# A selective-scan block and a routed feed-forward on one core: a state ring addressed by the pair's number within its step, and three ScalarE operations moved ahead of others

## The chip, the cores and the metric

One core of a Trainium2 chip runs the whole program in one launch. It has five engines: TensorE (PE in the profile; its weight loads are PEld), VectorE (DVE), ScalarE (ACT), GpSimd (POOL) and SyncE (SP), which here only issues transfers. Each engine runs its own instruction list in order, and they meet at semaphores. The metric is the device time of one execution in microseconds (us). All data is float32.

## The reference

Four sequences x (1024 positions, 1024 channels) with a context (1024 positions, 512 channels) go through a state-space layer and then a layer of routed experts. Cut to what matters:

```python
x = x + ssm(ctx, layernorm(x))       # z of the layer is the normalised x
x = x + ffn(layernorm(x))

def ssm(ctx, z):                      # DI=1024 channels e, N=16 states n, DC=4 taps
    u = silu(causal_conv4(in_proj_w @ ctx) + conv_b)
    dt_lo, B, C = split(x_proj_w @ u)            # 32, 16, 16 rows
    delta = softplus(dt_proj_w @ dt_lo + dt_b)
    # for each channel e, state n, over positions t:
    #   h[t] = exp(delta[t]*A[e,n]) * h[t-1] + delta[t]*u[t]*B[n,t]
    #   y[t] = sum_n h[t]*C[n,t]  + D[e]*u[t]
    return y * silu(z)

def ffn(v):                           # 8 experts, top 2 by a switch over the whole sequence
    gate, top = top_k(softmax(v.flat @ switch_w.T + switch_b), 2)
    o = sum_k gate_k * (gelu(v_heads @ w1[top_k] + b1) @ w2[top_k] + b2)
    return (v + o) @ w3.T + b3
```

The recurrence over t is one scan instruction of DVE for 128 channels, 512 positions and one state n.

## The kernel before

**Steps, pairs, slots.** A batch is cut into two halves of 512 positions and eight blocks of 128 channels, which gives 16 steps; g counts the steps over all four batches, 0 to 63. A step has 16 states n, taken as 8 pairs q; the instruction lists are written in slots, one slot for each pair, and each engine's function `slot(b, t)` writes what it does in slot q of step g. A fifth stretch of 240 slots is the tail, in which the feed-forward of the last batch runs. The feed-forward of batch b-1 is spread over the slots of batch b by a fixed table (`Schedule`).

**One pair through the engines.** ACT makes dA = exp(delta*A) for the two states (line 1189; a ring of 4, so a dA waits for the scan four states earlier). The product du*B comes either from DVE (`times_b`, line 1426) or, in batch 0 alone and there for the pairs 1, 2, 4, 5 and 6, from PE (line 891: the transposed du, duT, against a diagonal matrix of B). The product goes into one of three PSUM banks (two banks on pairs of DVE in later batches), so in batch 0 the product of state n waits for the scan of state n-3. DVE scans the two states (line 1450) into `h`. POOL multiplies both by C (line 812), in place in `h`. PE sums them over the states, transposed, into one PSUM bank, yT (`sum_pair`, line 905, eight matmuls), and counts `prod_summed`. Only then may `h` be written again.

**The ring.** `h` has three places for pairs (`RH`). The place is the pair's number over all steps, 8g+q, modulo 3. The scan of a pair therefore waits until the sum of the pair three earlier is done, across the border of two steps too.

**Order on PE.** `sum_pair(g, q-1)` is written in slot q. The sum of the last pair (7) of step g-1 is written in slot 0 of step g, behind what the table has there and, in batch 0, behind the products of the states 3 and 4 of step g. In slot 7 PE turns du for the next step (`turn_du`, line 872) behind the in_proj of a later step (line 843), and ahead of the sum of pair 6. In slot 2 `first_sum` adds D*u (uD, line 950) once DVE has read yT of the step before (line 1370).

**Order on ACT.** In slot 7: dA of the pair 7, then `copy_du` (line 1145) for the next step. In slot 0 of the next step: in the eighth step of each half (j = 7, g = 7, 15, 23, ...) the two copies of `split_rows` (lines 1127, 1128) which wait for x_proj on PE (line 855); then dA of pair 0, then in batch 0 `copy_duT` (line 1152, waits for `turn_du`), then uD (line 1195). In slot 1 (slot 2 where j = 7): dA of that pair, then `tap_one` (lines 1105/1106 or 1112/1115), the first tap of the convolution of the step nine later, on which DVE's three further taps (line 1288) build; the first of these stands ahead of that slot's first scan.

## Time and profile before

| what | value |
|---|---|
| median of 3 runs | 2518.03 us (2516.73 to 2518.56) |
| the profiled execution | 2518.56 us, its span 2516.8 us |
| DVE busy | 2157.6 us, 86% of the span |
| PE busy | 2025.6 us, 80% |
| ACT busy | 1545.5 us, 61% |
| POOL busy | 1444.6 us, 57% |
| mean granted clock of TensorE | 0.897 of full |

The span runs from the first to the last instruction; the profiled execution's own time holds 1.8 us more. Times of rows count from the span's start. The four batches of scans reach from 79 us to 2289 us; batch 0 (steps 0 to 15) ends at 562 us, and from then on there is only the tail. A row of the timeline gives start, length, engine, line, operation, output and inputs, and how many instructions it merges; in brackets stands how long the engine had been idle before it and on whom it waited. "issue" there means that the profile shows no releaser.

### The profile page before, as it was taken

What the parts mean: (1) busy time and instruction counts of PE and PEld (TensorE: products, weight loads), DVE (VectorE), ACT (ScalarE), POOL (GpSimd) and SP (SyncE); (2) the same over time, 40 slices, a digit from 0 to 9 for tenths busy, and PEclk for the clock granted to TensorE, in tenths of its full rate; (3) what the DMA queues carried; (4) which work ended last, traced back from release to release, by engine and by line L of the source; (5) the groups of instructions that cost most, each with busy time, mean ns of one, the idle gap of its engine ahead of it and who ended that gap; (6) DMA issues with size and microseconds to landing.
All of it is one profiled execution on the core that took longest, in us unless ns stands there. A gap on an engine that the chain in (4) does not pass through costs nothing.

```text
span 2516.8 us, 32784 instructions
## 1 busy us (share of the span) xinstructions
PE 2025.6 (80%) x10840; PEld 1205.0 (48%) x10840; DVE 2157.6 (86%) x2788; ACT 1545.5 (61%) x2237; POOL 1444.6 (57%) x990
## 2 busy tenths in 40 slices
PE   6797889976757897996757897897676897895899
PEld 2676676654433553544433454454443454453244
DVE  5899899979998899989999999998999899994210
ACT  2676566656658569645658658855677768852500
POOL 0687677767755556656756655664675566663000
PEclk9899999997878999997878998998787998997799
DMA  5312425564613744566632554565541264566411
GB/s 172 126 43 84 131 72 167 168 193 158 235 35 109 232 155 144 162 210 205 224 111 84 180 173 134 175 206 181 209 168 63 75 214 152 180 218 242 168 59 67
DMA packets 200186, 382.76 MB, mean 152 GB/s; under 512 B 31537, under 2 KB 97073, under 8 KB 200018
## 3 DMA queue, kind: packets, MB, share of 16 engines
q1 hardware_dynamic: 196848, 380.21, 46.0%
q8 instruction: 87, 1.43, 0.2%
q10 hardware_dynamic: 3170, 0.47, 0.1%
q14 instruction: 81, 0.66, 0.1%
HBM read 346.53 MB, written 34.08 MB: 151 GB/s over the span
## 4 chain that ended last, share of the span: by engine, by line
PE 41%; DVE 21%; issue 18%; ACT 13%; POOL 3%; DMA 2%; DVEq 0%; SPq 0%; ACTq 0%; POOLq 0%
PE dense L1078 13%; DVE h L1450 9%; PE dense L905 8%; PE dense L843 5%; ACT dA L1189 4%; DVE dense L1426 4%; PE dense L891 3%; POOL h L812 3%; DVE u L1288 2%; PE dense L855 2%; ACT L1156 2%; PE dense L1008 2%; PE dense L912 2%; ACT L1262 2%; PE dense L864 2%
## 5 line engine op out<-in xcount | busy, mean ns | idle before, releaser
L812 POOL TENSOR_TENSOR h<-h,Cb 128x1024 f32<-128x1024 f32 x512 | 1208.5, 2361 | 429.8 <-DVE h L1450 405.7
L1189 ACT ACTIVATE dA<-delta,Av 128x512 f32<-128x512 f32 x1024 | 705.4, 717 | 449.3 <-DVE h L1450 446.4
L905 PE MATMUL dense<-ident,h 128*128 128x128 f32 x4096 | 602.8, 298 | 179.0 <-POOL h L812 177.6
L905 PEld LDWEIGHTS dense<-ident,h 128*128 128x128 f32 x4096 | 518.4, 154 | 330.5 <-POOL h L812 240.0
L1450 DVE TENSOR_TENSOR_SCAN h<-dA,state,dense 128x512 f32<-128x512 f32 x512 | 628.4, 1267 | 30.5 <-issue 13.4
L1450 DVE TENSOR_TENSOR_SCAN h<-dA,dense 128x512 f32<-128x512 f32 x512 | 597.3, 1205 | 16.5 <-PE dense L905 8.0
L1426 DVE TENSOR_TENSOR dense<-dense,Bb 128x512 f32<-128x512 f32 x864 | 551.9, 685 | 1.6
L1078 PE MATMUL dense<-w3h,xT 128*128 128x512 f32 x832 | 388.9, 601 | 0.0
L806 POOL COPY state<-h 128x2 f32<-128x2 f32 x256 | 47.6, 186 | 356.1 <-DVE h L1450 354.6
L891 PE MATMUL dense<-Bb,duT 128*128 128x128 f32 x1280 | 181.0, 289 | 48.6 <-DVE h L1450 40.6
L1078 PEld LDWEIGHTS dense<-w3h,xT 128*128 128x128 f32 x832 | 148.6, 194 | 129.0 <-issue 129.0
L843 PE MATMUL dense<-ctxs,win 128*128 128x512 f32 x432 | 209.1, 629 | 1.2 <-ACT dtw L1128 0.7
L891 PEld LDWEIGHTS dense<-Bb,duT 128*128 128x128 f32 x1280 | 160.6, 198 | 80.3 <-issue 74.3
L864 PE MATMUL dense<-dtaug,dtw 33*128 33x512 f32 x128 | 91.3, 800 | 112.3 <-DVE u L1288 110.6
L1288 DVE SCALAR_TENSOR_TENSOR u<-dense,cw,u 128x511 f32<-128x511 f32 (+2 forms) x192 | 140.9, 734 | 41.9 <-ACT u L1106 22.7
L1156 ACT ACT_TABLE_LOAD x113 | 145.0, 1283 | 2.0
L1412 DVE TENSOR_TENSOR res<-dense,res 128x512 f32<-128x512 f32 x64 | 44.0, 687 | 118.1 <-PE dense L1078 117.9
L843 PEld LDWEIGHTS dense<-ctxs,win 128*128 128x128 f32 x432 | 84.2, 204 | 100.8 <-issue 100.8
L1008 PE MATMUL dense<-hs,w2s 128*64 128x512 f32 x224 | 74.7, 740 | 45.0 <-ACT hs L1262 44.2
L1055 PE MATMUL dense<-sww,row 128*32 128x256 f32 x1336 | 109.9, 413 | 1.2 <-ACT row L1230 1.0
L1145 ACT COPY dense<-du_s 128x512 f32<-128x512 f32 x64 | 37.6, 587 | 107.3 <-DVE dense L1426 107.3
L864 PEld LDWEIGHTS dense<-dtaug,dtw 33*128 33x128 f32 x128 | 23.1, 225 | 141.1 <-issue 140.9
(151 smaller groups left out, 2035.6 us busy)
## 6 DMA issues: line engine op xcount, KB each, us to landing
sww<-in_sw SPq DMA_DIRECT2D x170, 512.0 KB, 4.3
Cb<-bc_scratch SPq DMA_DIRECT2D x64, 512.0 KB, 5.7
Bb<-bc_scratch SPq DMA_DIRECT2D x54, 512.0 KB, 4.4
w3h<-in_sw SPq DMA_DIRECT2D x54, 512.0 KB, 8.5
w3h<-in_w3T SPq DMA_DIRECT2D x52, 512.0 KB, 5.1
row<-x_scratch SPq DMA_DIRECT2D x42, 512.0 KB, 4.9
xz<-in_x SPq DMA_DIRECT2D x64, 256.0 KB, 5.0
xt<-in_x SPq DMA_DIRECT2D x64, 256.0 KB, 4.1
```

The source lines that it names most:

```text
L812: e.tensor_tensor(h[:, s:s + 2, :], h[:, s:s + 2, :], Cb[:, 2 * q:2 * q + 2, :], ALU.mult).then_inc(prod_done, 1)
L843: mm = e.matmul(dense[:, bank, :], win[:, par, k, :], ctxs[:, k, :], start=(k == 0), stop=(k == DK - 1))
L864: e.matmul(dense[:, S, :], dtw[0:DR + 1, j * P:(j + 1) * P], dtaug[:], start=True, stop=True) \
L891: mm = e.matmul(dense[:, product_bank(g, n), k * P:(k + 1) * P], duT[:, g % 2, k, :], Bb[:, n, k * P:(k + 1) * P], start=True, stop=True)
L905: mm = e.matmul(yT[:, k, :], h[:, 2 * ((PAIRS * g + q) % RH) + i, k * P:(k + 1) * P], ident[:], is_transpose=True, start=False, stop=(q == ...
L1008: mm = e.matmul(dense[HD * i:HD * i + HD, bank, :], w2s[:], hs_of(b, hp)[:, i, :], start=True, stop=True)
L1078: mm = e.matmul(dense[:, bank, :], xT_of(b, uu)[:, d, k * P:(k + 1) * P], w3[:, d, :], start=False, stop=(d == J - 1), skip_group_check=True)
L1156: e.preload_act_table_set("natural_log_exp_and_others")
L1189: e.activation(dA[:, i % RA, :], delta[:, st % 2, :], ACT.Exp, scale=Av[:, j * N + n:j * N + n + 1]).then_inc(dA_done, 1)
L1288: i = e.scalar_tensor_tensor(out=u[:, G % UR, s:T], in0=dense[:, bank, 0:T - s], scalar=cw[:, j, k:k + 1], in1=u[:, G % UR, s:T], op0=ALU. ...
L1426: e.tensor_tensor(dense[:, product_bank(g, n), :], du[:], Bb[:, n, :], ALU.mult).then_inc(duB_done, 1)
L1450: e.tensor_tensor_scan(h[:, 2 * ((PAIRS * g + q) % RH) + n % 2, :], dA[:, (N * g + n) % RA, :], dense[:, product_bank(g, n), :], state[:, ...
```

## The change

Four edits, none of which adds or removes an operation.

1. The place in `h` becomes q modulo 3 in place of 8g+q modulo 3, on DVE, POOL and PE alike. Pairs 0 to 7 then take the places 0,1,2,0,1,2,0,1, and the next step begins at 0 again. The scans of pairs 3 to 7 wait as before for the sum three pairs earlier. Pair 0 now takes the place of pair 6 of the step before, and pair 1 that of pair 7, so their waits rise: pair 0 waits for the sum of pair 6 (before: pair 5), pair 1 for the sum of pair 7 (before: pair 6), pair 2 for the sum of pair 7 as before.
2. uD is computed ahead of the two dA of slot 0, not behind them.
3. `copy_duT` of step g+1 stands in slot 7 of step g, right behind `copy_du`, not in slot 0 of step g+1 behind two dA and, where j = 7, behind `split_rows`.
4. `tap_one` stands ahead of that slot's two dA, not behind them.

```diff
--- before.py
+++ after.py
@@ -799,7 +799,7 @@
                     e.tensor_tensor(xt[:], szT[:], xt[:], ALU.add).then_inc(x1_done, 1)
                 if b < NB:
                     th, j = divmod(st, J)
-                    s = 2 * ((PAIRS * g + q) % RH)
+                    s = 2 * (q % RH)
                     e.wait_ge(h_done, 1 + N * g + 2 * q + 2)
                     if th == 0:
 
@@ -902,7 +902,7 @@
                 e.wait_ge(prod_done, 1 + 1 + PAIRS * g + q + 1)
                 for i in (0, 1):
                     for k in range(TB):
-                        mm = e.matmul(yT[:, k, :], h[:, 2 * ((PAIRS * g + q) % RH) + i, k * P:(k + 1) * P], ident[:],
+                        mm = e.matmul(yT[:, k, :], h[:, 2 * (q % RH) + i, k * P:(k + 1) * P], ident[:],
                                       is_transpose=True, start=False, stop=(q == PAIRS - 1 and i == 1),
                                       skip_group_check=True)
                 mm.then_inc(prod_summed, 1)
@@ -1177,9 +1177,15 @@
                 G = g - 1 + AHEAD
                 if b < NB and late(b, t, 0) and st % J == J - 1 and c + 1 < NB * TH:
                     split_rows(c + 1)
+                if b < NB and late(b, t, conv_slot(st)) and G < ALL:
+                    e.wait_ge(du_s_done, 1 + g)
+                    tap_one(G, S, *chunk_block(G))
                 if b < NB:
                     th, j = divmod(st, J)
                     if q == 0:
+
+                        e.wait_ge(prod_summed, 1 + PAIRS * g + 1)
+                        e.activation(uD[:], u[:, g % UR, :], ACT.Copy, scale=Dv[:, j:j + 1]).then_inc(uD_done, 1)
 
                         e.wait_ge(evac[S], 1 + (last_step(b, st, "v") if g else FIRST_S + 1))
                     for n in (2 * q, 2 * q + 1):
@@ -1188,14 +1194,6 @@
                             e.wait_ge(h_done, 1 + i - RA + 1)
                         e.activation(dA[:, i % RA, :], delta[:, st % 2, :], ACT.Exp,
                                      scale=Av[:, j * N + n:j * N + n + 1]).then_inc(dA_done, 1)
-                    if q == 0:
-                        if g and g < STEPS:
-                            copy_duT(g)
-                        e.wait_ge(prod_summed, 1 + PAIRS * g + 1)
-                        e.activation(uD[:], u[:, g % UR, :], ACT.Copy, scale=Dv[:, j:j + 1]).then_inc(uD_done, 1)
-                    if late(b, t, conv_slot(st)) and G < ALL:
-                        e.wait_ge(du_s_done, 1 + g)
-                        tap_one(G, S, *chunk_block(G))
                     if q == 3:
 
                         if st == 0:
@@ -1205,6 +1203,8 @@
                             .then_inc(zn_done, 1)
                     if q == SLOTS - 1 and g + 1 < ALL:
                         copy_du(g + 1)
+                        if g + 1 < STEPS:
+                            copy_duT(g + 1)
                     if q == 4 and g + 1 < ALL:
                         e.wait_ge(du_s_done, 1 + g)
                         softplus_a(g + 1, (st + 1) % 2)
@@ -1444,10 +1444,10 @@
                     if n % 2 == 0:
 
 
-                        e.wait_ge(prod_summed, 1 + PAIRS + PAIRS * g + q - RH + 1)
+                        e.wait_ge(prod_summed, 1 + PAIRS + PAIRS * g + (q - RH + 1 if q >= RH else min(q - 1, 0)))
                     if th:
                         e.wait_ge(saved, 1 + PAIRS * (J * (b + 1)))
-                    e.tensor_tensor_scan(h[:, 2 * ((PAIRS * g + q) % RH) + n % 2, :], dA[:, (N * g + n) % RA, :], dense[:, product_bank(g, n), :],
+                    e.tensor_tensor_scan(h[:, 2 * (q % RH) + n % 2, :], dA[:, (N * g + n) % RA, :], dense[:, product_bank(g, n), :],
                                          state[:, j * N + n:j * N + n + 1] if th else 0.0, ALU.mult, ALU.add) \
                         .then_inc(h_done, 1)
                     if conv:
```

The lists of PE, DVE and POOL keep their order. On ACT, between two steps of batch 0 (L1145 copies du, L1152 duT, L1195 or after L1188 is uD, L1189 or after L1195 is dA, L1112 and L1115 are `tap_one`, L1156 loads a table), there stood:

```order
L1156 ACT_TABLE_LOAD
L1189 ACTIVATE dA<-delta,Av 128x512 x2
L1145 COPY dense<-du_s 128x512
L1189 ACTIVATE dA<-delta,Av 128x512 x2
L1152 COPY duT<-dense 128x512
L1195 ACTIVATE uD<-u,Dv 128x512
L1189 ACTIVATE dA<-delta,Av 128x512 x2
L1112 ACTIVATE u<-dense,edge,cw 128x1 x3
L1115 ACTIVATE u<-dense,cb,cw 128x509
```

and now stands:

```order
75 L1195 ACTIVATE dA<-delta,Av 128x512 x2
76 L1145 COPY dense<-du_s 128x512
77 L1152 COPY duT<-dense 128x512
78 L1188 ACTIVATE uD<-u,Dv 128x512
79 L1195 ACTIVATE dA<-delta,Av 128x512 x2
80 L1112 ACTIVATE u<-dense,edge,cw 128x1 x3
81 L1115 ACTIVATE u<-dense,cb,cw 128x509
82 L1195 ACTIVATE dA<-delta,Av 128x512 x6
```

The copy of duT and uD moved from behind the dA of pair 0 to ahead of it, and `tap_one` from behind the dA of pair 1 to ahead of it. In a step with j = 7 of a later batch (L1127 and L1128 are `split_rows`) ACT had:

```order
515 L1145 COPY dense<-du_s 128x512
516 L1127 COPY dtaug<-dense 32x512
517 L1128 COPY dtw<-dense 32x512
518 L1189 ACTIVATE dA<-delta,Av 128x512 x2
519 L1195 ACTIVATE uD<-u,Dv 128x512
520 L1189 ACTIVATE dA<-delta,Av 128x512 x4
521 L1105 COPY halo<-dense 128x3
```

and has:

```order
493 L1145 COPY dense<-du_s 128x512
494 L1127 COPY dtaug<-dense 32x512
495 L1128 COPY dtw<-dense 32x512
496 L1188 ACTIVATE uD<-u,Dv 128x512
497 L1195 ACTIVATE dA<-delta,Av 128x512 x4
498 L1105 COPY halo<-dense 128x3
```

uD moved in between `split_rows` and the dA of pair 0. PE's list in slots 7 and 0 of batch 0 is the same before and after (L843 in_proj, L905 the sums of pairs 5, 6 and at the end 7, L872 `turn_du`, L891 the products of the states 2, 3 and 4):

```order
198 L843 MATMUL dense<-ctxs,win 128x512 x4
199 L905 MATMUL dense<-ident,h 128x128 x8
200 L872 MATMUL dense<-ident,du_s 128x128 x4
201 L905 MATMUL dense<-ident,h 128x128 x8
202 L891 MATMUL dense<-Bb,duT 128x128 x12
203 L905 MATMUL dense<-ident,h 128x128 x8
```

Nothing moved there, but DVE's scan of pair 1 now waits for the last of these rows.

## Rows read from the trace of the kernel before

**Rows 1.** Stretches, batch 0 and the later ones: length; PE, PEld, DVE, ACT, POOL; clock.
```profile
100.00:562.00 462.00, 398.49 (x2799) 311.83 (x2797) 412.48 (x473) 305.54 (x462) 337.31 (x222) 0.97 0.38 117
562.00:2288.00 1726.00, 1364.59 (x7018) 773.83 (x7018) 1639.48 (x2121) 1157.92 (x1647) 1078.78 (x729) 0.88 0.49 161
```

**Rows 2.** Waits of DVE, 100 to 562 us: total us, times, longest.
```profile
DVE u L1288 <- ACT u L1106: 5.6, 4, 1.8
DVE u L1288 <- ACT u L1115: 4.4, 4, 1.1
```

**Rows 3.** Timeline from the end of step 8 to the second pair of step 9.
```profile
343.28 0.60 PE L872 MATMUL dense<-ident,du_s 128*128 128x128 f32 x4
...
343.92 0.59 ACT L1152 COPY duT<-dense 128x512 f32<-128x512 f32 x1 [0.76 <-PE dense L872]
344.40 0.72 ACT L1195 ACTIVATE uD<-u,Dv 128x512 f32<-128x512 f32 x1
344.66 2.44 DVE L1450 TENSOR_TENSOR_SCAN h<-dA,state,dense 128x512 f32<-128x512 f32 x2
345.02 1.32 ACT L1189 ACTIVATE dA<-delta,Av 128x512 f32<-128x512 f32 x2
346.07 2.30 PE L891 MATMUL dense<-Bb,duT 128*128 128x128 f32 x16 [0.36 <-DVE h L1450]
347.78 1.27 DVE L1450 TENSOR_TENSOR_SCAN h<-dA,state,dense 128x512 f32<-128x512 f32 x1
348.21 1.04 PE L905 MATMUL dense<-ident,h 128*128 128x128 f32 x8
```

**Rows 4.** Timeline of step 4, then of step 5 (from 215.09), DVE and PE.
```profile
183.40 0.60 PE L872 MATMUL dense<-ident,du_s 128*128 128x128 f32 x4
...
184.47 2.32 DVE L1450 TENSOR_TENSOR_SCAN h<-dA,dense 128x512 f32<-128x512 f32 x2
...
188.56 1.21 DVE L1450 TENSOR_TENSOR_SCAN h<-dA,dense 128x512 f32<-128x512 f32 x1
...
215.09 2.33 DVE L1450 TENSOR_TENSOR_SCAN h<-dA,dense 128x512 f32<-128x512 f32 x2
...
217.98 1.21 DVE L1450 TENSOR_TENSOR_SCAN h<-dA,dense 128x512 f32<-128x512 f32 x1
```

**Rows 5.** Timeline of step 7 (j = 7).
```profile
274.00 0.58 ACT L1127 COPY dtaug<-dense 32x512 f32<-32x512 f32 x1 [5.65 <-PE dense L855]
276.12 4.67 DVE L1450 TENSOR_TENSOR_SCAN h<-dA,dense 128x512 f32<-128x512 f32 x4 [3.35 <-ACT dA L1189]
284.55 0.69 DVE L1370 TENSOR_TENSOR szT<-dense,szT 128x512 f32<-128x512 f32 x1 [3.76 <-PE dense L905]
```

**Rows 6.** Timeline of step 8.
```profile
319.84 3.75 PE L891 MATMUL dense<-Bb,duT 128*128 128x128 f32 x16 [4.27 <-DVE h L1450]
321.42 1.27 DVE L1450 TENSOR_TENSOR_SCAN h<-dA,state,dense 128x512 f32<-128x512 f32 x1
...
323.38 1.92 PE L905 MATMUL dense<-ident,h 128*128 128x128 f32 x8
...
325.40 0.69 DVE L1370 TENSOR_TENSOR szT<-dense,szT 128x512 f32<-128x512 f32 x1 [0.24 <-PE dense L905]
```

**Rows 7.** Waits of DVE, 562 to 2288 us; then one stretch of it, columns as in rows 1.
```profile
DVE u L1288 <- ACT u L1115: 7.6, 7, 2.1
DVE u L1288 <- ACT u L1106: 3.9, 4, 1.0
...
1020.00:1110.00 90.00, 90.00 (x477) 47.60 (x476) 88.83 (x112) 50.41 (x72) 60.44 (x36) 0.99 0.63 199
```

**Rows 8.** Timeline at the starts of steps 29 and 31.
```profile
1041.54 2.44 DVE L1450 TENSOR_TENSOR_SCAN h<-dA,state,dense 128x512 f32<-128x512 f32 x2
1042.97 1.09 PE L905 MATMUL dense<-ident,h 128*128 128x128 f32 x8
...
1115.05 2.45 DVE L1450 TENSOR_TENSOR_SCAN h<-dA,state,dense 128x512 f32<-128x512 f32 x2 [5.87 <-issue]
```

## The prediction, made before the changed kernel ran

> **What bounds the kernel now.** I read the busy times by stretch first: DVE is busy 412 of 462 us in batch 0 and 1639 of 1726 us in batches 1 to 3, PE 398 and 1365, at a granted clock of 0.97 and 0.88 [rows 1]. So DVE sets the pace of the scans, PE is close behind it, and any new wait of DVE is paid unless a wait that DVE already has swallows it. Second, DVE's waits. The only ones that the edits can remove are those of its taps (line 1288) on `tap_one`: 5.6 and 4.4 us in batch 0 [rows 2], 7.6 and 3.9 us later [rows 7], 21.5 us in all. Third, the timeline at the border of two steps, since all four edits act there.
>
> **Edit 1, the ring.** Pair 0 now waits for the sum of pair 6, pair 1 for that of pair 7. In step 9 [rows 3] the scans of pair 0 run from 344.66 to 347.10 and pair 1 starts at 347.78, behind a tap. The sum of pair 7 ends at 348.21 + 1.04 = 349.25, 1.47 later. That is structural. In batch 0 PE has the products of the states 3 and 4 ahead of that sum (the row of 346.07), and the product of state 4 needs the bank that the scan of state 1 frees. So the chain is: end of the scan of state 1, a product (about 1.1 us), the sum (1.04 us), then pair 1: 349.25 - 347.10 = 2.15 us, which shifts along with any delay of the scans. Passing the semaphore takes 0.1 us (a sum ends at 323.38 + 1.92 = 325.30 and DVE starts at 325.40 [rows 6]). So pair 1 starts 2.24 us after pair 0 ends, and not after one tap, 0.68 us.
>
> **Edits 2 and 3, uD and duT on ACT.** In step 9 the dA of pair 0 is made before `copy_duT` starts at 343.92 [rows 3]. Afterwards it stands behind `copy_duT`, and that waits for `turn_du`, which PE ends at 343.28 + 0.60 = 343.88. From the same rows: duT starts 0.04 later, uD 0.48 after it (344.40), the next activation 0.62 after that (345.02), the first dA takes 0.72 (as uD does), and 0.1 passes. So pair 0 can't start before the end of `turn_du` + 1.95 us: 345.83 in place of 344.66, 1.17 us late. `turn_du` hangs, through in_proj on PE and the szT of ACT, on scans of the same step before, so this too is paid in each step anew. The sum of pair 6 ends about 344.76 and is hidden behind it.
>
> **Batch 0, step by step.** The same three rules on each step:
> - Step 9: pair 0 at 345.83, its end 348.27, pair 1 at 350.51 in place of 347.78: 2.7 us. Steps 10 to 13 come to the same 2.7 (in 11 to 13 the ACT term is up to 2.9, but it takes in a tap's wait of up to 1.8 [rows 2]). Five steps: 13.7.
> - Step 4 [rows 4]: `turn_du` ends at 184.00, pair 0 at 185.95 and not 184.47, its end 188.27, pair 1 at 190.51 and not 188.56: 1.95 us; its tap's wait of 1.1 us is gone and yet gains nothing, since the sum comes later than the tap. Steps 1 to 4: 7.8.
> - Steps 5 and 6 [rows 4]: DVE has other work ahead (layernorm statistics), so the ACT term is hidden; 217.42 + 2.24 = 219.66 against 217.98: 1.7 each, 3.4.
> - Step 7 [rows 5]: `split_rows` now begins not at 274.00 but behind duT at about 275.1, uD comes between it and dA, so pair 0 starts at 277.7 and not 276.12. In_proj waits for `split_rows`' bank, so the sum of pair 7 shifts from 284.45 to about 285.4. DVE already waits 3.76 us for that sum at line 1370, but had done the scans of pair 1 before; now they come behind it: 285.45 + 2.33 = 287.8 against 284.55, 3.3. Step 15 is alike, 3.2.
> - Step 8 [rows 6]: the sum of pair 7 ends at 323.38 + 1.92 = 325.30; DVE's work from pair 1 at 321.42 to 325.40 - 0.24 = 325.16, 3.74 us, now comes behind it: line 1370 at 325.40 + 3.74 in place of 325.40.
> - Step 14: 1.6.
>
> Together 36.6 us. Without edits 2 and 3 the same sum gives 26.7 (the sums of pair 6 then decide pair 0, 0.1 to 1.9 us late), so the ACT order carries 10 of it.
>
> The only early start that edit 3 could give is the first PE product, which waits on duT; but in a usual step `copy_duT` waits for `turn_du` anyhow (it is idle 0.76 us before it [rows 3]), so it is nothing in 13 steps of 15. In steps 7 and 15 duT comes 2 us earlier, and the next product still needs the scan of state 0: nothing.
>
> **Batches 1 to 3.** DVE makes all products there, 1.27 us more between pair 0 and pair 1, and PE has no product ahead of the sum. I compared the end of each sum of pair 6 and 7 with the start of the pair that will wait for it, over 48 steps. In 27 steps neither is late by over 0.1 us. A late one is swallowed where DVE later waits for PE anyway. In step 29 it is 2.52 us (1042.97 + 1.09 against 1041.54 [rows 8]), but PE is never idle from 1020 to 1110 us (90.00 of 90.00 [rows 7]), and at step 31 DVE waits 5.87 us for a dA behind x_proj on that same PE [rows 8]: DVE then only waits earlier. Steps 24 to 26, 29, 30, 40 to 42, 45 and 46 are of this kind. The other eleven (1.6 us in steps 31 and 47, 1.0 and 1.2 in 19 and 51, 0.2 to 0.8 in seven more) come to 8.6 us with 0.3 left of the ten. uD ahead of dA costs only where DVE already waits for that dA, in the five steps with j = 7, 0.7 us each, in two of which the sum hides it: 2.2. Edit 4 gains the tap waits, of which I take 10.8 of 11.5, since `tap_one` overtakes two dA, 1.33 us, and the waits are 0.5 to 2.1. Sum: 8.6 + 2.2 - 10.8 = 0. Its bounds: +25 if none of the late sums is swallowed (26.6 in all), uD costs all of 3.6 and half the taps' gain is lost; -9 if all are swallowed.
>
> **Sum.** The profiled execution took 2518.56 us (span 2516.8), 0.5 above the median of the three runs. 2518.6 + 36.6 + 0 = 2555.2 against it, 2555 against the median: 1.5% slower.
>
> **TensorE's clock.** In step 8 PE had been idle for 4.27 us, and then eight matmuls of a sum took 1.92 us instead of 1.04 [rows 6]: the lower of its two levels, 1.2 GHz. The new waits make PE wait for DVE as well: after the sum of pair 7 it now waits for the scan of state 2, some 1.3 us, three times less than the idle time in step 8. So I take no change of level. In bounds: nothing, or in each of 15 steps a product and a sum at half speed on the path, 2 x 0.88 us, 26 us.
>
> The Trainium skill, TensorE: Matmul & The Clock Gate, section "Part 1: The HAM clock gate", says that the throttled state is the default and that activity releases it; it speaks against a change that adds waits on both sides. By it the sum would be 2555 if these short waits leave PE busy enough, 2581 if not; this trace agrees that a long idle stretch is followed by half speed.
>
> **Rivals.**
> - The ACT term isn't paid (chance 0.15): if duT's chain has slack that the added ring waits create, PE reaching `turn_du` earlier relative to DVE, only the ring's 26.7 remain in batch 0: 2545, and down to 2538 where later waits of DVE swallow some of it. For it: PE still has idle time in batch 0, 63 us [rows 1]. Against: it is idle there since it waits for scans, so it shifts with them.
> - More than forecast (0.10): the clock's 26 us or unabsorbed waits of batches 1 to 3, 2568 to 2581. For it: PE's 90 us without a gap were found in one stretch, and the clock of the later batches is 0.88 on the mean [rows 1]. Against: the waits added there are a third of the idle time that led to half speed.
> - Faster (0.04): edit 4 gives its 21.5 us and duT's copy some 4 us in steps 7 and 15, and PE, relieved of waits for duT, gets the sum of pair 7 done before DVE asks: 2518.6 - 21.5 - 4 = 2493. It would need that sum 1.5 us earlier in a usual step of batch 0. Against: state 4's product stands ahead of it and can't start before state 1 is scanned.
> - No difference that can be told (0.03): the waits cost 21 us and the taps give back as much, or the ring's places turn out not to bind: 2518.
>
> The forecast itself has 0.68, and by its own bounds 2546 to 2566. Range 2538 to 2572. What a measurement here can tell from no change is about 0.2% (5 us). Faster 0.04, same 0.03, slower 0.93.
>
> **What would show it.** In the changed profile DVE's waits at line 1450 on PE's sums grow by 20 us or more, most of it once a step in steps 1 to 15; its waits there on dA grow by about 10 us; the tap waits at line 1288 fall to nearly none. Batch 0 is 34 to 39 us longer, batches 1 to 3 within 10 of before, the tail the same. The forecast is wrong if in a step like 9 pair 1 does not start 2.2 us after pair 0, if pair 0 starts on time although duT is copied ahead, or if the loss lies in the later batches.

## The result, and the profile after

| what | before | after |
|---|---|---|
| median | 2518.3 us (2516.7 to 2518.7, 4 runs) | 2559.3 us (2552.8 to 2564.0, 4 runs) |
| ratio, 95% interval | | 1.016 (1.0141 to 1.0178) |
| the profiled execution, its span | 2518.56, 2516.8 us | 2556.93, 2555.1 us |

The change makes the kernel 1.6% slower. The forecast was 2555, its range 2538 to 2572. Head of the page of the profile after:

```profile
span 2555.1 us, 32784 instructions
...
PE 2032.3 (80%) x10840; PEld 1210.5 (47%) x10840; DVE 2157.7 (84%) x2788; ACT 1543.7 (60%) x2237; POOL 1444.5 (57%) x990
```

No engine has more work: the instruction counts are those of before, and DVE is busy 2157.7 us, before it was 2157.6. PE is busy 6.7 us longer (2032.3 against 2025.6) with the same 10840 matmuls. What was added is waiting. The view of two stretches says where (length; PE, PEld, DVE, ACT, POOL with instructions; granted clock, DMA share, GB/s); they answer to those of [rows 1], batch 0 and then batches 1 to 3:

```profile
101.00:604.00 503.00, 407.52 (x2799) 317.01 (x2797) 413.69 (x474) 305.97 (x466) 338.01 (x222) 0.95 0.34 108
604.00:2328.00 1724.00, 1362.85 (x7018) 773.90 (x7018) 1638.42 (x2121) 1156.04 (x1644) 1077.97 (x729) 0.89 0.49 162
```

Batch 0 takes 503 us in place of 462, with DVE as busy as before (414 against 412); the three later batches take 2 us less. Measured scan by scan, batch 0 ends 41.4 us later than before and batch 3 39.9 us later; the tail is 1.6 us shorter. The clock of batch 0 is 0.95 where it was 0.97. The waits of DVE (in all us, times, longest), in the first stretch and, behind the dots, in the second:

```profile
DVE h L1450 <- PE dense L905: 44.1, 30, 7.2
DVE h L1450 <- ACT dA L1195: 30.8, 14, 7.3
...
DVE h L1450 <- PE dense L905: 28.9, 22, 3.8
DVE h L1450 <- ACT dA L1195: 17.8, 7, 6.0
...
DVE res L1412 <- PE dense L1078: 5.0, 3, 2.8
...
DVE u L1288 <- ACT u L1115: 0.9, 2, 0.7
```

In batch 0 the scans now wait 44.1 us for PE's sums (before 6.7) and 30.8 us for dA (before 9.3), and the two rows of the taps [rows 2] are gone. These two kinds grew by 58.9 us together, and 18.0 us of others went: 10.0 of the taps and 8.0 at line 1370. The difference, 40.9 us, is what batch 0 lost. In the later batches the scans' waits for sums rose from 7.5 to 28.9 us, and yet no time was lost: others shrank, those of line 1412 from 12.0 to 5.0 us, those of the taps [rows 7] from 11.5 to 0.9, those of line 1318 from 17.3 to 12.4.

The border of steps 8 and 9, the place of [rows 3], is the clearest picture of it (a row: start, length, engine, line, operation; in brackets the idle time before it and the releaser):

```profile
364.16 0.60 PE L872 MATMUL dense<-ident,du_s 128*128 128x128 f32 x4
...
364.80 0.59 ACT L1152 COPY duT<-dense 128x512 f32<-128x512 f32 x1 [2.02 <-PE dense L872]
365.28 0.72 ACT L1188 ACTIVATE uD<-u,Dv 128x512 f32<-128x512 f32 x1
...
365.90 1.32 ACT L1195 ACTIVATE dA<-delta,Av 128x512 f32<-128x512 f32 x2
366.70 2.45 DVE L1450 TENSOR_TENSOR_SCAN h<-dA,state,dense 128x512 f32<-128x512 f32 x2 [1.07 <-ACT dA L1195]
...
368.13 2.30 PE L891 MATMUL dense<-Bb,duT 128*128 128x128 f32 x16 [1.53 <-DVE h L1450]
369.07 0.72 DVE L1288 SCALAR_TENSOR_TENSOR u<-dense,cw,u 128x511 f32<-128x511 f32 x1
...
370.26 1.04 PE L905 MATMUL dense<-ident,h 128*128 128x128 f32 x8
371.51 1.28 DVE L1450 TENSOR_TENSOR_SCAN h<-dA,state,dense 128x512 f32<-128x512 f32 x1 [1.71 <-PE dense L905]
```

`turn_du` ends at 364.76 and pair 0 starts at 366.70, 1.94 us later (forecast 1.95). Pair 0 ends at 369.15. PE makes the products of the states 3 and 4, then the sum of pair 7, which ends at 371.30, 2.15 us behind the scan (forecast 2.15). Pair 1 starts at 371.51, 2.36 us behind pair 0 (forecast 2.24). Both shifts are there, in the sizes that were read from the trace of before. The row of 368.13 also shows PE's side: it stood still for 1.53 us, since DVE had waited first.

### The profile page after: what moved, and what is told of

Read it like the earlier page. It is cut to its first block, busy times and chain, and to the rows that moved or that the text cites. A ratio compares the mean times of both kernels' runs of the same rounds, so it can differ in the third digit from the quotient of the medians.

```text
span 2555.1 us, 32784 instructions
## 1 busy us (share of the span) xinstructions
PE 2032.3 (80%) x10840; PEld 1210.5 (47%) x10840; DVE 2157.7 (84%) x2788; ACT 1543.7 (60%) x2237; POOL 1444.5 (57%) x990
## 4 chain that ended last, share of the span: by engine, by line
PE 29%; DVE 18%; issue 15%; ACT 8%; POOL 5%; DMA 1%; SPq 0%; DVEq 0%; POOLq 0%; ACTq 0%
PE dense L1078 11%; DVE h L1450 8%; PE dense L905 6%; POOL h L812 4%; PE dense L843 4%; DVE dense L1426 3%; ACT dA L1195 2%; DVE u L1288 2%; PE dense L855 1%; ACT L1156 1%; PE dense L1008 1%; PE dense L998 1%; PE dense L1055 1%; ACT hs L1262 1%; PE dense L864 1%
## 5 line engine op out<-in xcount | busy, mean ns | idle before, releaser
L1195 ACT ACTIVATE dA<-delta,Av 128x512 f32<-128x512 f32 x1024 | 700.6, 717 | 473.5 <-DVE h L1450 471.3
L905 PE MATMUL dense<-ident,h 128*128 128x128 f32 x4096 | 603.2, 298 | 179.4 <-POOL h L812 178.1
L905 PEld LDWEIGHTS dense<-ident,h 128*128 128x128 f32 x4096 | 519.0, 155 | 329.9 <-POOL h L812 244.2
L891 PE MATMUL dense<-Bb,duT 128*128 128x128 f32 x1280 | 186.0, 292 | 77.3 <-DVE h L1450 72.7
L891 PEld LDWEIGHTS dense<-Bb,duT 128*128 128x128 f32 x1280 | 164.1, 201 | 111.6 <-issue 109.5
L843 PE MATMUL dense<-ctxs,win 128*128 128x512 f32 x432 | 210.6, 633 | 1.2 <-ACT dtw L1128 0.7
L843 PEld LDWEIGHTS dense<-ctxs,win 128*128 128x128 f32 x432 | 84.6, 205 | 101.7 <-issue 101.7
L1145 ACT COPY dense<-du_s 128x512 f32<-128x512 f32 x64 | 37.6, 587 | 110.9 <-DVE dense L1426 110.9
L1008 PE MATMUL dense<-hs,w2s 128*64 128x512 f32 x224 | 71.0, 705 | 40.9 <-ACT hs L1262 39.6
```

The source lines that it names most:

```text
L843: mm = e.matmul(dense[:, bank, :], win[:, par, k, :], ctxs[:, k, :], start=(k == 0), stop=(k == DK - 1))
L891: mm = e.matmul(dense[:, product_bank(g, n), k * P:(k + 1) * P], duT[:, g % 2, k, :], Bb[:, n, k * P:(k + 1) * P], start=True, stop=True)
L905: mm = e.matmul(yT[:, k, :], h[:, 2 * (q % RH) + i, k * P:(k + 1) * P], ident[:], is_transpose=True, start=False, stop=(q == PAIRS - 1 and ...
L1195: e.activation(dA[:, i % RA, :], delta[:, st % 2, :], ACT.Exp, scale=Av[:, j * N + n:j * N + n + 1]).then_inc(dA_done, 1)
```

## The experiments

Each time is a median with its lowest and highest run, beside runs of the kernel before on the same chip; "over before" is the difference of the two medians, and comparisons between kernels go by it. "Batch 0" is how much later the last scan of batch 0 ends in the profile than before, "all" the same for batch 3.

| kernel | edits | us | over before | ratio (95%) | batch 0 | all |
|---|---|---|---|---|---|---|
| after | 1 to 4 | 2559.3 (2552.8 to 2564.0) | +41.0 | 1.0160 (1.0141 to 1.0178) | +41.4 | +39.9 |
| after, again | 1 to 4 | 2557.5 (2553.1 to 2565.5) | +40.0 | 1.0156 (1.0142 to 1.0170) | +45.5 | +47.1 |
| ring only | 1 | 2556.5 (2555.1 to 2561.0) | +39.7 | 1.0166 (1.0149 to 1.0183) | +35.0 | +39.4 |
| ring and tap | 1, 4 | 2550.0 (2549.1 to 2551.3) | +34.3 | 1.0139 (1.0122 to 1.0156) | +37.0 | +35.0 |
| ACT only | 2 to 4 | 2508.2 (2502.3 to 2513.4) | -8.7 | 0.9967 (0.9955 to 0.9979) | +9.0 | -4.7 |
| uD only | 2 | 2513.4 (2508.2 to 2519.9) | -4.1 | 0.9987 (0.9974 to 0.9999) | -3.2 | -5.4 |
| duT only | 3 | 2527.9 (2527.4 to 2528.4) | +11.1 | 1.0045 (1.0029 to 1.0062) | +15.7 | +11.8 |
| tap only | 4 | 2493.6 (2487.3 to 2495.1) | -23.2 | 0.9912 (0.9895 to 0.9928) | -11.3 | -31.5 |
| sum first | 1 to 4, and PE's order | 2523.6 (2519.2 to 2526.7) | +7.9 | 1.003 (1.002 to 1.004) | +7.0 | +4.6 |
| ring, tap, sum first | 1, 4, and PE's order | 2511.3 (2505.9 to 2522.9) | -6.2 | 0.9981 (0.9969 to 0.9994) | -2.7 | -5.7 |
| kept busy | 1 to 4, and a fill on PE | 2554.1 (2549.6 to 2557.1) | +38.4 | 1.0152 (1.0135 to 1.0169) | +38.0 | +37.5 |
| kept busy in part | the same in fewer steps | 2555.7 (2552.5 to 2556.4) | +38.2 | 1.0149 (1.0135 to 1.0163) | +39.9 | +38.0 |
| tap and more | 4, PE's order, `split_rows` | 2485.3 (2484.3 to 2486.1) | -30.4 | 0.9881 (0.9865 to 0.9898) | -11.5 | -32.3 |

### The ring alone

```diff
-  s = 2 * ((PAIRS * g + q) % RH)
+  s = 2 * (q % RH)
...
-  e.wait_ge(prod_summed, 1 + PAIRS + PAIRS * g + q - RH + 1)
+  e.wait_ge(prod_summed, 1 + PAIRS + PAIRS * g + (q - RH + 1 if q >= RH else min(q - 1, 0)))
```

> The kernel before with edit 1 alone: the places of h go by the pair's number within its step, and the waits of pairs 0 and 1 are the later ones. Theory (both causes add, ring the larger): pair 1 in steps 1 to 15 waits for the sum of pair 7 behind a product, 26.7 us in batch 0 and about 9 in the later ones, so 2518 + 35 = 2553 (2546 to 2558); DVE's waits on the sums at the scans grow by 25 us or more, those on dA stay. Rival (ACT order is what costs, the sums are done in time once dA isn't late): 2518 to 2524. Rival (the ring is all of the loss): 2559.

2556.5 us: edit 1 alone costs 39.7 us, nearly all that the whole change costs. In batch 0 it is 35.0, where the working gave 26.7. The waits of DVE, 104 to 597 us:

```profile
DVE h L1450 <- PE dense L905: 53.5, 43, 7.0
DVE h L1450 <- ACT dA L1189: 11.9, 5, 5.6
```

The sums are the reason, in 43 waits: pair 0 waits for one too, where in the changed kernel the wait for dA covered that. Taken apart by the scans' starts, the pairs 0 and 1 of the 15 borders carry 10.0 and 26.4 us; inside the steps some is won in steps 7 and 15 and some lost in others, 2.8 in step 8, 1.7 in step 3 and 1.0 in step 10. Those three have more time at half clock than before (13.7 us against 6.8 in step 8, 6.8 against 3.4 in step 3, 3.4 against none in step 10).

### The three edits on ACT, together and one by one

ACT only is the three edits of ScalarE as shown ahead, with the ring of before. Tap only:

```diff
+                if b < NB and late(b, t, conv_slot(st)) and G < ALL:
+                    e.wait_ge(du_s_done, 1 + g)
+                    tap_one(G, S, *chunk_block(G))
                 if b < NB:
...
-                    if late(b, t, conv_slot(st)) and G < ALL:
-                        e.wait_ge(du_s_done, 1 + g)
-                        tap_one(G, S, *chunk_block(G))
```

duT only:

```diff
-                        if g and g < STEPS:
-                            copy_duT(g)
...
                         copy_du(g + 1)
+                        if g + 1 < STEPS:
+                            copy_duT(g + 1)
```

uD only:

```diff
                     if q == 0:
+                        e.wait_ge(prod_summed, 1 + PAIRS * g + 1)
+                        e.activation(uD[:], u[:, g % UR, :], ACT.Copy, scale=Dv[:, j:j + 1]).then_inc(uD_done, 1)
...
-                        e.wait_ge(prod_summed, 1 + PAIRS * g + 1)
-                        e.activation(uD[:], u[:, g % UR, :], ACT.Copy, scale=Dv[:, j:j + 1]).then_inc(uD_done, 1)
```

> The kernel before with edits 2, 3 and 4 and the old ring. Theory: in batch 0 the dA of pair 0 is late behind duT and uD, 20.7 us summed over the steps, of which the taps' 10 us come back; later +3.6 for uD and -10.8 for the taps: 2518 + 10.7 - 7.2 = 2522 (2516 to 2528). Rival (ACT order is the whole cause): 2550 to 2560. Rival (dA isn't late without the ring's waits): about 2500.

> The kernel before with edit 4 alone: the first tap of the convolution ahead of the two dA of its slot. Theory: DVE's tap waits, 21.5 us from 100 to 2288 us, nearly all go and nothing else is late: 2518 - 20 = 2498 (2494 to 2503). Rival (the dA behind the tap is late instead, so DVE waits at its scan): 2514 to 2520. Rival (PE sets the pace of the stretches where the taps wait): 2508 to 2512.

> The kernel before with edit 3 alone: duT copied in slot 7 behind du. Theory: ACT stands at the wait for turn_du ahead of two dA that it made before while waiting; dA, uD and the first tap of batch 0 all come 1.33 us (two dA) later in 10 steps, some 2 us in steps 7 and 15: 2518 + 15 to 17 = 2534 (2528 to 2540), all of it in batch 0. Rival (dA has slack enough, 1.9 to 2.1 us in most steps): 2518 to 2521. Rival (duT earlier helps PE): below 2515.

> The kernel before with edit 2 alone, uD ahead of the dA of pair 0. Theory (uD costs only in the seven steps with j = 7, where DVE already waits for that dA, 0.7 us each; elsewhere dA has 1.9 us of slack or more): before + 3.6 to 5, so 2520 to 2522. Rival (uD is hidden everywhere): within 1 us of before. Rival (uD pushes copy_duT and so PE's products in batch 0): + 8 or more.

- Tap only: 2493.6, expected 2498 (2494 to 2503). DVE's waits at line 1288 in batch 0 fall from 10.0 to 2.0 us, and the kernel gains 23 us (31.5 in the profiled execution, which was the shortest of its four). Pair 1 starts 1.2 us earlier in each of steps 1 to 4, 12 and 13, nearly the 1.33 us that two dA take on ACT, and 8.8 us earlier in all of batch 0. Not all of the 23 us need be the taps': the profiled execution has 443.7 us at half clock where the one of before has 518.8, and no run separates the two.
- duT only: 2527.9, expected 2534 (2528 to 2540). Its 15.7 in batch 0 came as expected. The miss is in the later batches, where no edit acts and 3.9 us were gained: steps 21 and 22 are 7.2 us shorter, with 17.1 us at half clock against 30.7, and they are 5.9 to 7.9 us shorter in nine of the thirteen profiles, whatever the edit.
- uD only: 2513.4, expected a loss of 3.6 to 5 us, and the medians show a gain of 4.1, just clear of no change by its interval. The loss that was expected is excluded; the size of the gain is not settled. In the kernel before ACT stands idle for 0.76 us ahead of `copy_duT` [rows 3]. With uD ahead of dA that work falls into the idle time: in the steps 9 and 10 of this run `copy_duT` starts right behind the dA, and `tap_one` comes some 0.6 us earlier. The taps' waits (line 1288, 1289 in this run) fall to 5.5 us, from 10.0. The larger gains, 3.2 us in step 1 and 1.3 to 1.5 in steps 3 and 4, stand where the half clock of before is missing (6.8, 3.4 and 3.4 us), so part of them is the clock's. In step 7, where uD does cost, pair 0 starts 0.6 us later, and the step is 2.0 us longer with 3.4 us more at half clock.
- ACT only: 2508.2, expected 2522 (2516 to 2528). Batch 0 came out at +9.0 against 10.7; the later batches gained 13.7 and not 7.

So with the old ring the three edits together gain 8.7 us, and duT's copy is the only one of them that costs. On top of the new ring the three gain nothing (+41.0 and +40.0 against +39.7): edit 4 is worth 5.4 us there (+34.3 against +39.7) and not 23, and edits 2 and 3 then cost 5.7 to 6.7 (+40.0 and +41.0 against +34.3).

### Ring and tap

The two diffs shown, 1 and 4 alone.

> The kernel before with edits 1 and 4, so the changed kernel without the moves of duT and uD. Theory (edits 2 and 3 cost on top of the ring, since dA of pair 0 is later than the sum of pair 6; the taps gain only in batches 1 to 3): edit 1 alone took 2556.5, so 2543 (2536 to 2548), and the moves of duT and uD are 12 to 20 us of the changed kernel's loss. Rival (the ring's waits hide duT and uD wholly): 2556 to 2560, like the changed kernel.

2550.0, seven over what was expected and outside its range. Since the sum of pair 7 decides when pair 1 starts, a first tap that is ready earlier gains nothing in the steps of batch 0: batch 0 ends 37.0 us late with it and 35.0 without, and pair 1 is late by 26.3 us in the 15 steps with it and by 26.4 without.

### PE's order: the sum of pair 7 ahead of the products

If the new wait costs what it does because two products stand ahead of that sum on PE, then moving the sum, and nothing else, takes the cost away. On top of the changed kernel the sum moves, in batch 0, ahead of all that stands before it in slot 0: the products of the states 3 and 4 and, in steps 7 and 15, in_proj.

```diff
+                    if q == 0 and g:
+                        sum_pair(g - 1, PAIRS - 1)
                     times_b_at(N * g + 2 * q + 3)
...
-                if late(b, t, 0):
+                if late(b, t, 0) and b:
                     sum_pair(g - 1, PAIRS - 1)
```

> The changed kernel with one move on PE: in batch 0 the sum of pair 7 stands in slot 0 ahead of the products of the states 3 and 4 and of in_proj, not behind them. Theory (pair 1 waits 2.24 us behind pair 0 only since a product that needs state 1's scan stands ahead of the sum): the sum is done before pair 0 ends, pair 1 starts 0.7 us after it, 1.5 us less in each of some 12 steps and 3.3 us less in steps 7 and 15: 2559 - 25 = 2534 (2528 to 2542). Rival (PE or POOL is simply late with the sum, whatever the order): 2553 to 2560. Rival (the half clock of TensorE is most of the ring's loss): 2548 to 2556.

2523.6, 7.9 over before where the changed kernel is 41.0 over it: 33 us are gone, 8 more than expected. DVE's waits, 104 to 569 us:

```profile
DVE h L1452 <- ACT dA L1197: 30.8, 15, 7.3
...
DVE h L1452 <- PE dense L905: 6.5, 15, 0.8
```

The wait for dA stays at 30.8 to the tenth, the one for sums falls from 44.1 to 6.5. Step 9 of it:

```profile
345.84 2.45 DVE L1452 TENSOR_TENSOR_SCAN h<-dA,state,dense 128x512 f32<-128x512 f32 x2 [1.07 <-ACT dA L1197]
...
346.07 1.09 PE L905 MATMUL dense<-ident,h 128*128 128x128 f32 x8 [0.34 <-POOL h L812]
...
347.26 2.30 PE L891 MATMUL dense<-Bb,duT 128*128 128x128 f32 x16
348.21 0.72 DVE L1290 SCALAR_TENSOR_TENSOR u<-dense,cw,u 128x511 f32<-128x511 f32 x1
...
348.85 1.27 DVE L1452 TENSOR_TENSOR_SCAN h<-dA,state,dense 128x512 f32<-128x512 f32 x1
```

The sum ends at 347.16, inside the scans of pair 0, and pair 1 follows one tap behind. Pair 0 keeps its 1.07 us for dA. Over the 15 steps pair 0 starts 20.7 us and pair 1 then -11.2 us later than before (21.1 and 25.7 in the changed kernel); ACT only, with the old ring, has 20.8 and -11.2. With the sum first the new ring costs nothing more at these starts, where the late dA covers the wait for the sum of pair 6. The two costs are thus separate, and the order on PE is the cause of the larger one.

> The kernel before with edits 1 and 4 and the sum of pair 7 first in slot 0 of batch 0 (so e5_ring_tap with one move on PE). Theory (with that sum done in time the ring's waits cost only the late sums of pair 6 in batch 0, 0.1 to 1.9 us, some 8 us, and those of batches 1 to 3, some 6 to 9): 2494 of edit 4 alone + 14 = 2508 (2502 to 2514), 42 below e5_ring_tap. Rival (the ring costs by more than that order): 2525 to 2550.

The same move on PE with edits 1 and 4 alone (the lines of both are shown above). 2511.3, inside the 2502 to 2514 expected, 6.2 under before where ring and tap is 34.3 over it. DVE's waits, 104 to 560 us:

```profile
DVE h L1452 <- PE dense L905: 18.3, 25, 2.1
```

The ring's price on top of the tap, 57.5 us between tap only and ring and tap, is then 17.0. Tap only lacks the move on PE, whose worth with the old ring was not measured by itself; "tap and more" has it beside the tap and one more edit, and its batch 0 ends as that of tap only does (-11.5 and -11.3). Half of that, 8.6 us, lies in batch 0 by the two profiles, where pair 0 still starts late for the sum of pair 6 (11.1 us in 15 steps); the rest lies in the later batches, where PE's order is as it was.

### TensorE's clock: PE kept busy in the new waits

Batch 0 came out 4.8 us longer than worked out, and its time at half clock rose from 34.9 to 51.7 us. Step 1 of the changed kernel, PE alone, then that stretch (columns as in the two stretches above), and behind it the same place in the kernel before:

```profile
108.10 1.04 PE L905 MATMUL dense<-ident,h 128*128 128x128 f32 x8
110.64 1.13 PE L891 MATMUL dense<-Bb,duT 128*128 128x128 f32 x8 [1.50 <-DVE h L1450]
113.55 1.12 PE L950 MATMUL dense<-ident,uD 128*128 128x128 f32 x4 [1.78 <-DVE szT L1370]
114.46 1.91 PE L905 MATMUL dense<-ident,h 128*128 128x128 f32 x8
...
105.00:131.00 26.00, 21.95 (x136) 18.77 (x135) 20.57 (x22) 17.16 (x27) 18.36 (x15) 0.80 0.14 42
```

```profile
107.62 1.13 PE L891 MATMUL dense<-Bb,duT 128*128 128x128 f32 x8 [0.70 <-DVE h L1450]
110.53 0.82 PE L950 MATMUL dense<-ident,uD 128*128 128x128 f32 x4 [1.78 <-DVE szT L1370]
111.14 1.91 PE L905 MATMUL dense<-ident,h 128*128 128x128 f32 x8
```

PE waits not once but twice, 1.50 and 1.78 us with 1.13 us of work between, and behind the second wait eight matmuls of a sum take 1.91 us, against 1.04 ahead of them: the lower of the two levels, 1.2 GHz. Only the first wait is longer than before (0.70 us); the second and the half speed behind it were there. Nor does the pair of waits decide by itself: steps 1 to 6 all have it, and the level fell at two of the six in this profile and at five in the second profile of the same kernel. To test whether more work in these waits keeps the clock up, sixteen transposes that nobody needs are put into these two waits, in steps 1 to 15 (and, in part, in the steps 1 to 5 of each half only):

```diff
+            def fill(g):
+                for k in range(8):
+                    e.transpose(dense[:, F0, (k % TB) * P:(k % TB + 1) * P], ident[:], ident[:])
...
                     if q == 2:
+                        if g:
+                            fill(g)
                         first_sum(g)
...
                 if late(b, t, 0):
                     sum_pair(g - 1, PAIRS - 1)
+                    if b == 0:
+                        fill(g)
```

> The changed kernel with 16 more transposes of the identity on PE in each of steps 1 to 15, into a PSUM bank that nobody reads then, where PE waits for scans (behind the sum of pair 7 and ahead of first_sum). In batch 0 the changed kernel has 52 us at half clock, the kernel before 35. Theory (the new waits of PE come in pairs, let the clock fall, and that is the 5 to 8 us by which the forecast of the ring was short): the granted clock from 100 to 600 us rises from 0.96 to 0.98 or more and the time falls by 4 to 9 us, 2551 to 2555. Rival (the half clock is not on the path): 2557 to 2561. Rival (the added work of 31 us itself gets in the way): above 2563.

```profile
110.35 1.13 PE L891 MATMUL dense<-Bb,duT 128*128 128x128 f32 x8 [0.63 <-DVE h L1459]
111.31 1.04 PE L957 MATMUL dense<-ident 128*128 128x128 f32 x8
113.26 0.66 PE L950 MATMUL dense<-ident,uD 128*128 128x128 f32 x4 [0.91 <-DVE szT L1379]
113.75 1.04 PE L905 MATMUL dense<-ident,h 128*128 128x128 f32 x8
...
105.00:131.00 26.00, 23.33 (x166) 19.24 (x166) 24.04 (x27) 17.72 (x28) 20.47 (x18) 1.00 0.14 42
```

With the fill both waits are shorter, the clock of the stretch is 1.00 and not 0.80, the sum takes 1.04 us, and step 1 is 3.7 us shorter than in the changed kernel. So a busier PE keeps the clock up here. On the whole it is worth little: the half-clock time of batch 0 goes from 51.7 to 36.0 us, batch 0 is 3.4 us shorter, and the steps 6, 8 and 15 are 1.4, 1.1 and 1.7 us longer, each with 2.5 to 3.4 us more at half clock. 38.4 over before against 41.0 and 40.0, with runs that overlap: the sign is likely, the size is not settled.

> The changed kernel itself once more, on the chip of the next three runs: 13 executions so far took 2553 to 2564 us, the kernel before 2513 to 2519. Theory (its time spreads since the new waits sit close to where TensorE's clock falls): again 2553 to 2564, the longer the lower the mean granted clock (0.895 to 0.904). Rival (chip or chance): no relation of time and clock.

The changed kernel once more. Its five executions took 2553.1 us at a mean granted clock of 0.903 to 2565.5 us at 0.895, much as expected. The profiled one was the longest, and the stretch of batch 0 reads:

```profile
104.00:608.00 504.00, 411.84 (x2777) 321.32 (x2776) 411.77 (x471) 304.41 (x463) 334.85 (x220) 0.94 0.34 108
```

The clock is 0.94 where the first profile had 0.95. Batch 0 ends 45.5 us late here and 41.4 there, with 70.7 and 51.7 us at half clock: 19 us more of it came with 4.1 us more time. With that rate the 16.8 us by which the changed kernel exceeds the one before are worth 3.6 us, an estimate from one pair of executions of the same program, where no edit can be the reason. The places differ from one execution to the next: step 1 has 10.2 us at half clock in the first profile and is 3.1 us longer than before, and 3.4 us and 0.4 us in the second.

> As e7_keep_busy, but the added transposes only in the ten steps of batch 0 with j = 1 to 5, where PE's waits are longest and its other work least; in steps 6 and 8 e7 lost 1.1 to 1.4 us each to the added work. Theory (the half clock costs 4 to 8 us): the changed kernel of the same chip less 3 to 7 us, and a narrower spread. Rival (it is not on the path): within 1.5 us of the changed kernel, or above.

2555.7 (2552.5 to 2556.4), and batch 0 1.5 us shorter than in the changed kernel's first profile, 5.6 shorter than in its second. By the medians the size stays open: 1.8 us less, where 3 to 7 were expected; the runs lie within 4 us of each other where those of the changed kernel lie within 12. The profile says more. The ten filled steps have no half clock at all and take 304.3 us from start to start; the two profiles of the changed kernel have 20.5 and 27.3 us at half clock there and take 310.8 and 311.7. That gain of 6.5 to 7.4 us is mostly lost again in steps 6 and 8, which have no fill in this run and are 1.9 and 3.4 us longer than in the first profile, with 6.8 and 13.7 us at half clock against none and 3.4. So it was not the added work that made these steps longer in the run before, as the expectation has it.

### A version that beats both

Tap only already does. On top of it come the sum first on PE, and `split_rows` behind the dA of pair 0, since in the steps with j = 7 those dA stand behind `split_rows`, which waits for x_proj (in [rows 5] ACT is idle 5.65 us for it and DVE 3.35):

```diff
-                if b < NB and late(b, t, 0) and st % J == J - 1 and c + 1 < NB * TH:
-                    split_rows(c + 1)
...
+                    if late(b, t, 0) and st % J == J - 1 and c + 1 < NB * TH:
+                        split_rows(c + 1)
```

> The kernel before with edit 4, with the sum of pair 7 first in slot 0 of batch 0, and with split_rows behind the dA of pair 0 where j = 7 and not ahead of it. Theory: edit 4 alone took 2494; DVE's waits for dA at the first scan of steps 7, 15, 23, ... (3.4, 5.6, 0.8, 5.9, 0.6, 5.4, 2.2 us, 24 in all) go for the most part, some come back behind x_proj at the next scans; the waits at line 1370 in steps 7 and 15 (7.7 us) go: 2470 (2462 to 2482). Rival (PE's x_proj sets these stretches, so the same time is lost one pair later): 2484 to 2494.

2485.3, 30 us below the kernel before on its chip, and the best of all, yet 15 above what was expected and where the rival had it. Counted from the start of the step ahead, pair 0 of the steps 15, 31 and 47 does come 6.7, 6.2 and 5.5 us earlier (against tap only: 5.8, 5.5, 5.5), and in the same steps 4.3, 6.9 and 5.4 us of it are gone again: the rest of the step hangs on x_proj as well. What one wait gave was taken by the next.

## Why the prediction held where it did and missed where it did

The shift of each start against the kernel before, summed from the scans of batch 0 and set beside the prediction's steps (half clock: us of it in the changed kernel and before):

| steps | forecast | pair 0 | pair 1 | rest of the step | sum | half clock |
|---|---|---|---|---|---|---|
| 1 to 4 | 7.8 | 5.9 | 2.1 | 0.5 | 8.5 | 13.6, 13.6 |
| 5, 6 | 3.4 | 0.0 | 3.5 | 0.0 | 3.5 | 0, 0 |
| 7 | 3.3 | 1.7 | 7.2 | -3.6 | 5.3 | 17.1, 6.8 |
| 8 | 3.7 | 0.0 | 3.0 | -0.3 | 2.6 | 3.4, 6.8 |
| 9 to 13 | 13.7 | 10.0 | 4.6 | 1.5 | 16.1 | 6.8, 0 |
| 14, 15 | 4.8 | 3.5 | 5.4 | -4.5 | 4.4 | 6.8, 4.4 |
| start | 0 | | | | 1.0 | 5.1, 4.3 |

- **Where it goes: right.** Batch 0 carries the loss, the later batches and the tail don't. With the sum moved ahead on PE most of the loss is gone (sum first: from 41.0 to 7.9 us), so the mechanism is shown and not only argued.
- **The two rules at a step's border: right.** 1.94 and 2.15 us were forecast as 1.95 and 2.15. In steps 1 to 4 pair 0 and pair 1 together shift by 2.00 us (forecast 1.95), in 5 and 6 by 1.73 (1.7), in 9, 10, 12 and 13 by 2.85 (2.7), in 14 by 1.7 (1.6). These shifts are the same within 0.02 us in the second profile of the changed kernel. In 11 it is 3.25: the ACT term is 1.9 there, and pair 1 doesn't take all of it in.
- **The taps' waits: right.** They vanish, and in batch 0 gain nothing on top of the ring.
- **Two of the signs that were named: missed.** DVE's waits for dA in batch 0 grew by 21.5 us where about 10 were forecast, and batch 0 is 41.4 us longer (45.5 in the second profile), not 34 to 39.
- **Steps 7, 8 and 15** came to 5.3, 2.6 and 2.7, where 3.3, 3.7 and 3.2 were forecast. In step 7 the dA reaches DVE at 290.75 and pair 1 at 300.28:

```profile
287.54 0.59 ACT L1152 COPY duT<-dense 128x512 f32<-128x512 f32 x1 [6.24 <-PE dense L872]
288.03 0.57 ACT L1127 COPY dtaug<-dense 32x512 f32<-32x512 f32 x1
...
290.75 2.33 DVE L1450 TENSOR_TENSOR_SCAN h<-dA,dense 128x512 f32<-128x512 f32 x2 [5.03 <-ACT dA L1195]
...
292.12 1.13 PE L891 MATMUL dense<-Bb,duT 128*128 128x128 f32 x8 [2.78 <-DVE h L1450]
...
293.08 5.29 PE L843 MATMUL dense<-ctxs,win 128*128 128x512 f32 x8
...
300.28 2.33 DVE L1450 TENSOR_TENSOR_SCAN h<-dA,dense 128x512 f32<-128x512 f32 x2 [7.20 <-PE dense L905]
```

  The order of events is the forecast one, `split_rows` behind duT and pair 1 behind the sum. What is new is the row of 293.08: the eight matmuls of in_proj ahead of that sum take 5.29 us. In the kernel before they took 3.60:

```profile
277.19 2.05 PE L891 MATMUL dense<-Bb,duT 128*128 128x128 f32 x16 [1.77 <-ACT duT L1152]
279.08 3.60 PE L843 MATMUL dense<-ctxs,win 128*128 128x512 f32 x8
```

  The difference, 1.7 us, is most of the 2.0 by which step 7 was forecast too short. PE waited 2.78 us ahead of it, since the dA came late, where it waited 1.77 before. The level was low for some of these matmuls in both profiles of the changed kernel and in ACT only, each with that longer wait; the two runs with the fill have the wait of 2.78 us too, and in them it did not fall.
- **"I take no change of level": this step failed.** The prediction set one new wait of PE, 1.3 us, against the 4.27 us of [rows 6] and took so short a wait for harmless. In the kernel before the level already fell in step 1 behind waits of 0.70 and 1.78 us. In the changed kernel the first of them is 1.50 us (1.63 in step 9), and in step 7 PE waits 2.78 us ahead of in_proj, a wait that the prediction does not have. The half-clock time of batch 0 went up by 16.8 us, and by 35.8 in the second profile: in both by 10.2 in step 7 and by 3.4 each in steps 9 and 10. In steps 1 to 4 it is 13.6 us before and after in the first profile. It is the term of the sum that was mis-sized: taken as 0, it is about 3.6 to 8 us of the 41.4 and 45.5 (an estimate at the rate of 4.1 us for 19), well inside its bound of 26. The rule that the prediction weighed in TensorE: Matmul & The Clock Gate, section "Part 1: The HAM clock gate", of the Trainium skill (throttled by default, released by activity) spoke against "no change", and the runs agree with it in direction: clock 0.80 in 105 to 131 us, 1.00 in the same stretch once PE is filled.
- **The split of the sum: near at the pairs' starts.** 26.7 and 10 were forecast for the ring and the ACT order. Batch 0 ends 35.0 us late with the ring alone, and the changed kernel's 41.4 and 45.5 leave 6.4 and 10.5 for the ACT order, but such a difference holds the clock of both executions. The starts of the pairs 0 and 1, less what steps 7 and 15 give back, come to 29.6 us with the ring alone and to 38.7 and 40.2 in the two profiles of the changed kernel (forecast 26.7 and 36.6). By them the ring was forecast 2.9 too small, and the ACT order is 9.1 to 10.6. The other 5.4 us of the ring alone lie for the most part inside steps 3, 8 and 10, where its half clock is longer than before. The rival "the ACT term isn't paid" falls with that: pair 0 starts 11.1 us later in batch 0 than with the ring alone.
- **Batches 1 to 3: near in sum, and in part by luck: -1.5 against 0,** and +1.6 in the second profile. Steps 21 and 22 alone are 7.0 us shorter than before in the first profile, with 17.1 us at half clock against 30.7, and 1.2 shorter in the second, with 30.7. The profiles of uD only and duT only are 6.5 and 7.2 us shorter in these two steps as well, and the kernel before has no second profile that would show how its own time moves there. That the late sums, uD and taps balance as listed (8.6, 2.2, 10.8) is not shown: the ring alone costs 4.4 us there, uD alone gains 2.2 and the tap alone gains 20.2, of which 7.9 lie in steps 21 and 22. With the clock of each execution going another way there, the terms can't be told apart.
- **The upper bound:** the prediction gives its forecast "by its own bounds" as 2546 to 2566, but its bound of +25 for batches 1 to 3 alone leads to 2580. The median of 2559.3 does not depend on which is used.
- **uD's price: not there when alone,** where the medians show a gain; within the whole change it stands behind duT, where there is no idle time for it to fall into.

Open: how the 4.8 us over the forecast divide. The start of batch 0 (1.0), step 11 (0.5) and the clock (3.6, estimated) make 5.1, steps 8 and 15 gave back 1.6, and 1.3 stay without an owner. A ring with four places, another way to take the wait away, was not tried.

## What to carry to other kernels

When a buffer's place is renumbered, ask which instruction now releases the place and what stands ahead of that instruction on its engine. Here two products stood there, one of which needs a scan that can't start earlier, so a sum that was off the path came onto it, and pair 1 started 2.2 us behind pair 0 at a usual step and not 0.7; moving it to the head of its slot in PE's list gave back 33 of 41 us. An early place in an in-order list is a price for all behind it: the copy of duT, moved up, made each step's first dA wait for `turn_du`, while the kernel with only the first tap moved up was 23 us faster. And before small terms are told apart by the difference of two profiles, compare their clocks: two executions of one program ended batch 0 4.1 us apart.

## What the runs showed of the hardware

- Of the changed kernel the first 13 executions took 2552.8 to 2564.0 us, and the time falls as the mean granted clock rises: 2552.8 at 0.904, 2556.9 at 0.900, 2563.9 at 0.895. The kernel before shows the same slope over less: 2513.3 at 0.901, 2518.6 at 0.897. Ring, tap and sum first go from 2505.9 at 0.907 to 2522.9 at 0.896. A difference of 5 us between two such kernels needs many runs; one profile doesn't settle it.
- Two waits of PE, 1.50 and 1.78 us with 1.13 us of work between them, stand in steps 1 to 6 of both profiles of the changed kernel, and the level fell at 7 of these 12; with waits of 0.63 and 0.91 us at the same place and 1.04 us more of work ahead of each, in steps 1 to 5 of both filled runs, it fell at none of 10.
- The same eight matmuls of in_proj took 3.60 us in step 7 before, or 5.29 when the level fell among them.
